# Graph network, middle passes: where ScalarE takes the deviation of a quad

**Profiler page.** How to read it: one execution, slowest core, us unless ns; L and a number is a source line. 1 busy time by engine, 2 the same in 40 slices (tenths; PEclk the granted TensorE clock), 3 DMA queues, 4 the chain that set the end, 5 groups by cost and what they waited for, 6 DMA issues and landing times. The chain is left out here.

```text
span 7598.5 us, 170019 instructions
## 1 busy us (share of the span) xinstructions
PE 6354.2 (84%) x41862; PEld 5335.9 (70%) x41862; DVE 5151.5 (68%) x18665; ACT 3590.8 (47%) x10102; POOL 4630.2 (61%) x3930
## 2 busy tenths in 40 slices
PE   8899999999979888888879888888889888888800
PEld 7788888888868666666678667777678667767600
DVE  4699999999968666666668544444478544444478
ACT  2577777777768322222268422222268322222255
POOL 2466656566522588888832588888822578888811
PEclk9999999999989889998889899989999888888955
DMA  8433333333367444444467544444467444444477
GB/s 260 137 67 75 71 70 71 72 71 70 72 192 253 115 71 73 72 72 73 72 183 256 126 74 75 75 74 75 73 200 256 109 73 75 73 75 74 72 250 263
DMA packets 693121, 866.71 MB, mean 114 GB/s; under 512 B 241146, under 2 KB 481502, under 8 KB 693046
## 3 DMA queue, kind: packets, MB, share of 16 engines
q0 software_dynamic: 363776, 514.66, 34.5%
q1 hardware_dynamic: 328982, 350.86, 16.1%
q10 hardware_dynamic: 288, 0.33, 0.0%
HBM read 446.67 MB, written 418.76 MB: 114 GB/s over the span
## 5 line engine op out<-in xcount | busy, mean ns | idle before, releaser
L770 PE MATMUL c_p_z<-s_c_same_b,s_c_mid 128*128 128x256 f32 x3528 | 1316.5, 460 | 324.7 <-DVE s_c_mid L734 321.9
L623 POOL DMA_INDIRECT base<-s_c_out,s_c_slot x784 | 1288.6, 1644 | 279.1 <-issue 236.6
L651 ACT COPY s_c_zt<-c_p_z 128x768 f32<-128x768 f32 x588 | 469.5, 799 | 2013.3 <-PE c_p_z L771 2013.3
L612 POOL DMA_INDIRECT s_c_rows<-table,s_c_from_index x1176 | 1183.2, 1006 | 386.7 <-issue 354.1
L289 POOL DMA_INDIRECT base<-a_out,a_slot x392 | 647.1, 1651 | 632.9 <-PE a_p_xd L471 453.7
L783 PE MATMUL c_p_out<-w_c_out,s_c_zt 128*128 128x160 f32 (+3 forms) x7056 | 1003.0, 295 | 2.3 <-ACT s_c_out L662 1.7
L770 PEld LDWEIGHTS c_p_z<-s_c_same_b,s_c_mid 128*128 128x128 f32 x3528 | 630.4, 223 | 492.9 <-DVE s_c_mid L734 448.7
L783 PEld LDWEIGHTS c_p_out<-w_c_out,s_c_zt 128*128 128x128 f32 x7056 | 965.6, 204 | 2.9 <-ACT s_c_out L662 2.0
L334 ACT ACTIVATE a_prod<-a_tb,a_attr 128x160 f32<-128x160 f32 x3136 | 936.6, 417 | 17.4 <-PE a_tb L456 17.3
L771 PEld LDWEIGHTS c_p_z<-s_c_same_a,s_c_mid 128*128 128x128 f32 x3528 | 798.1, 226 | 146.4
L1188 PE MATMUL n_p_o<-w_node_a,s_n_xta 128*128 128x256 f32 x2352 | 781.4, 414 | 43.5 <-ACT s_n_tout L1050 33.7
(11 more groups left out here) (146 smaller groups left out, 15395.3 us busy)
## 6 DMA issues: line engine op xcount, KB each, us to landing
s_n_src<-base SPq DMA_DIRECT2D x392, 320.0 KB, 3.2
base<-s_n_bout POOLq DMA_DIRECT2D x294, 320.0 KB, 2.5
table<-s_n_tout POOLq DMA_DIRECT2D x294, 320.0 KB, 3.3
s_c_target_row<-dst_row SPq DMA_DIRECT2D x294, 256.0 KB, 3.1
acc<-w_zeros SPq DMA_DIRECT2D x49, 648.0 KB, 3.4
s_n_agg<-acc SPq DMA_DIRECT2D x98, 324.0 KB, 3.6
f_src<-x_segments SPq DMA_DIRECT2D x98, 320.0 KB, 4.1
base<-f_bout POOLq DMA_DIRECT2D x98, 320.0 KB, 4.0
```

The source lines that it names most:

```text
L612: pool.indirect_dma_start(rows[:, j, t, :], None, table, bass.IndirectOffsetOnAxis(ap=from_index[:, c, 2 * r + t:2 * r + t + 1], axis=0)). ...
L623: pool.indirect_dma_start(acc, bass.IndirectOffsetOnAxis(ap=slot[:, j % 4, t:t + 1], axis=0), out[:, j % 2, t, :], None, compute_op=ALU.ad ...
L651: nc.scalar.copy(zt[:, j % 2, :, :].rearrange("p k e -> p (k e)"), p_z[j % 2][:, 0:6 * P]).then_inc(z_copied, 1)
L770: nc.tensor.matmul(z, mid[:, s, 1, k, :], same_b[:, s, :], start=True, stop=False)
```

**Old kernel.**

- time, median of 3 runs: 7598.29 us (7595.4 to 7599.62)
- the profiled execution: 7600.09 us, span 7598.5 us
- busy, whole span: PE 84%, DVE 68%, ACT 47%, POOL 61%
- busy in 2200 to 2250 us (first middle pass): PE 47.48 us, DVE 43.81 us, ACT 42.17 us of 50
- granted PE clock there, DMA: 1.00; 0.76 busy, 252 GB/s
- transfers of 320 KB, issue to landing: load 3.2 us, store of `base` 2.5 us, store of `table` 3.3 us

**Computes.**

```python
def _layernorm(x, axis=-1, eps=1e-05):
    m = jnp.mean(x, axis=axis, keepdims=True)
    v = jnp.var(x, axis=axis, keepdims=True)
    return (x - m) / jnp.sqrt(v + eps)
...
x = _layernorm(x + _L0_gnn_ref(x, edge_index, ...), axis=-1)
x = _layernorm(x + _L1_gnn_ref(x, node_vec1, src, dst, ...), axis=-1)
# inside a layer, per node (x0: 64 scalars, x1: 32 vectors, z = node_vec1):
s0, s1 = x0 @ W_sc0 * z / 8, einsum('nuc,uw->nwc', x1, W_sc1) * z / sqrt(32)   # self term
h0, h1 = x0 @ W_l1_0 * z / 8, einsum('nuc,uw->nwc', x1, W_l1_1) * z / sqrt(32) # rows that edges gather
```

**Patch.** In each step ACT takes the deviation of quad c+1, between the message rows and the copies of the transposes, where it took that of quad c+2 at the end of the step. Counted by quads, the square root comes one step boundary and four message rows later; its waits, operands and semaphores are as they were. The change is in `middle_pass`, in the ACT block.

```diff
             def step(i, c):
                 messages(quad(i, c - 2))
+                deviation(quad(i, c + 1))
                 copy_t(quad(i, c))
                 normalize_high(quad(i, c + 1))
-                deviation(quad(i, c + 2))
             node_turns(act, step)
```

**Effect.** Change in run time: -0.39%.

The changed kernel takes 7568.51 us (median of 6 runs, 7567.92 to 7571.96) against 7598.35 us before (6 runs): a ratio of 0.9961, 95% interval 0.9948 to 0.9974, or 29.8 us less. The forecast was 7,540 us with a range from 7,505 to 7,585 us: faster, as forecast, but by half of the 59 us that the sum gave.

A forecast was written before the change was run, and what follows sets the result against it. TensorE, waiting for ACT's first low message row, was taken to set the order. From 3.87 to 3.67 us a quad, 0.20 x 294 = 59 us saved, gave 7,540 us, range 7,505 to 7,585 us in 8 of 10 cases.

The forecast's parts named there:

- the sum: Three middle passes, 98 quads each: 0.20 us saved on each of 294 quads, 59 us in all.
- the wait of 0.50 us: End of ACT's step: deviation's wait for DVE's means, 0.50 us, leaves the path before the messages with the 0.30 us operation.
- some 0.1 us of an inner step of 3.69 us: Inside a turn: only some 0.1 us can go before the loop of products, high rows and low row closes.
- DVE's work would just fit: DVE's reciprocal waits for the later square root; 0.38 us of existing waiting lets about 3.5 us work a quad fit.
- the longer step at the head of each turn: Head of each turn of four: a longer step, held in the 3.87 us, should shrink but not vanish; no size given.
- 3.6 us inside a turn: Steps inside a turn: 3.69 us less some 0.1 us gives 3.6 us.
- the 26.6 us of the weight loads: TensorE ahead of its products: 26.6 us standing still over 65 quads, 0.41 us a quad, until ACT's first low row.
- The 3.87 us: Time a quad before the change, from a 250 us stretch of one middle pass; 294 quads take about 1,138 us.
- The way to a slower kernel: Late reciprocal delays normalized rows, TensorE also waits ahead of transposes: 0.1 us a quad more, 7,628 us; chance of slower 0.08.

**Why the prediction was right in direction and twice too large.**

**Main cause of the measured gain.** Before the change ACT ended each step with a square root that waits for DVE's means, and once in four steps the end of the loop's turn came right behind it, ahead of the message rows that free PE's product banks. The branch ran only once the square root had been released (2229.9 us, square root at 2229.84 us; the same in all 66 turns of the three passes), and the messages started 0.71 us after the square root, where inside a turn they started 0.20 us after it. That made the fourth step 4.12 to 4.19 us long; with the change it is 3.69 to 3.70 us. The fourth steps of the three middle passes fell by 27.6 us in sum, the passes as a whole by 25.1 us (1122.1 to 1097.0 us). Two runs show it. With the square root left ahead of the messages and only the turn's end moved ahead of it, still waiting 0.49 us a quad for the means, the kernel took 7575.65 us against 7592.73 us, 17 us less. With nothing moved in the kernel before and two turns in one loop iteration of ACT it took 7578.68 us, 14 us less, and within that kernel the step into a turn took 4.11 to 4.19 us with the end of ACT's loop in it and 3.75 to 3.83 us without. The changed kernel took 28 us less than a kernel before of 7592.47 us. The other 11 us came only with the square root and its wait behind the messages as well. Most of them lie at the turn too: with the square root ahead the fourth step was 3.75 to 3.90 us, with it behind 3.69 to 3.70 us, 7.6 us in sum over the passes; of the other steps the first ones give 6.0 us more and the third ones take back 4.9 us. There the trace shows a register operation more than in an inner step, held back until the square root was released; that it costs this time is read from the trace and not tested.

**That the wait of 0.50 us and the square root would leave the path in front of the messages was right, and worth next to nothing inside a turn.** The wait went from 32.0 us to 0.0 us in a 250 us stretch, and the inner steps of the first pass went from 3.81, 3.70 and 3.80 us to 3.77, 3.69 and 3.79 us.

**The failed step: that some 0.1 us of an inner step of 3.69 us could go.** Nothing of it did. I had taken the end of PE's fourth product from the timeline (2238.21 us) and held the 0.13 us up to ACT's next row (2238.34 us) for slack. After the change ACT waits for that product in every one of 66 quads, and its row still starts as late behind the end shown. The changed kernel, 2235 to 2236.5 us:

```profile
2235.15 0.33 PE L1189 MATMUL n_p_o<-w_node_b,s_n_xtb 128*128 128x64 f32 x2
...
2235.61 0.40 ACT L1047 ACTIVATE s_n_tout<-n_p_o,w_z_node 128x160 f32<-128x160 f32 x1 [0.25 <-PE n_p_o L1189]
...
2235.98 0.70 ACT L1050 ACTIVATE s_n_tout<-n_p_o,w_z_node 128x160 f32<-128x160 f32 x2
...
2236.43 0.19 PEld L1188 LDWEIGHTS n_p_o<-w_node_a,s_n_xta 128*128 128x128 f32 x1 [0.21 <-ACT s_n_tout L1050]
```

The product is shown to end at 2235.48 us (2235.15 + 0.33), and the row released by it starts at 2235.61 us: 0.13 us pass between the two with ACT idle, so this is hand-over from one engine to the other and not slack. The Trainium skill, page "Perfetto Trace Analysis", section "Summary: the profiler window per engine type", says the same of the view: a matmul's end in a profile is an estimate, and the passing on of the semaphore is not in it. The 0.13 us here agrees with that. In the shortest steps the loop closes as 2.97 us from PE's first weight load to ACT's row of tile 3 (2228.95 to 2231.92), 0.29 us to the row of tile 0 (2232.21) and 0.44 us to PE's next weight load (2232.65), 3.70 us in all. The kernel before had an inner step of 3.69 us: it was at this floor already. PE alone is not the floor, as its weight loads still stand idle for 0.22 us in such a step. The loop itself is read from waits and starts, and two runs meant to test it do not. With the row of tile 3 cut from 160 to 32 columns (7563.07 us against 7564.45 us) the next row started no sooner, since it waits for a self term of DVE that ended only 0.13 us ahead of it. With the low row moved ahead of the wait for the fourth product (7635.48 us) ACT and DVE waited for each other. So that PE and ACT alone set this floor is argued from the trace, and supported only by the run on DVE below.

**That DVE's work would just fit was nearly right.** DVE gave up 0.38 us a quad of waiting for the high rows and got 0.24 us of waiting for the square root. In the first and third pass it holds two steps of four at 3.77 to 3.79 us. In such a step above, the row of tile 0 starts 0.37 us after that of tile 3, where 0.29 us is usual; DVE's self term of tile 0, for which it waits, starts at 2235.51 us, lasts 0.35 us and ends 0.12 us ahead of it. With DVE's statistics of one tile cut to 32 of 160 columns these steps fell to 3.70 us in the first pass and the time from 7564.45 to 7555.78 us, while the 3.70 us steps stayed. The second pass has a step of 3.93 us in each turn that was 3.71 us before the change; with the short statistics it was 3.82 us, so DVE has a part in it, and the rest is open.

**That the longer step at the head of each turn would shrink but not vanish had the sign right and the weight wrong.** It had no term of its own in the sum, though it was the whole gain; 3.6 us inside a turn and 3.67 us in the mean leave 3.88 us for it, and it fell to 3.69 us. A row of the kernel before could have given its price: PE's products stood still for 8.4 us in 17 waits in 250 us, about one wait a turn, which over the 1122.1 us of the passes is an estimated 38 us. The prediction read the 26.6 us of the weight loads as idle time of TensorE; those waits come in every quad, and 15.1 us of them were still there after the change.

**The sum.** Forecast 0.20 us x 294 = 59 us, from 3.87 us a quad down to 3.67 us. The 3.87 us were read in the first pass alone; over three passes it was 1122.1 / 291 = 3.86 us, and it became 1097.0 / 291 = 3.77 us: 0.09 us a quad, not 0.20. The term that was mis-sized is the inner step. The sum began from one of 3.69 us, the shortest of three, and took it to 3.6 us; after the change the three were 3.75 us in the mean of the first pass, and 0.15 us on three steps of four is 0.11 us a quad, about the size of the miss. The range held because its slow end asked for only 13 us, and that the time fell into it is in part luck: the gain came from the step that the sum did not price. The way to a slower kernel, PE kept waiting ahead of its transposes, came only as 0.4 us in 250 us.

**What to carry to other kernels.**

When a loop has a few unrolled steps per turn, take the length of each step by its place in the turn before pricing a change: a mean hides that one of them pays for the branch. Count the waits in a row as well as adding them up: 17 waits in 64 quads point at something that happens once in four steps. Put the end of an engine's turn behind work that needs no late wait, so that the branch runs while the engine is still busy, and not behind an instruction that waits for another engine. And before a gap between a producer's shown end and a consumer's start is counted as slack, look for a place where the consumer is known to wait: the gap that remains there is the hand-over.

**What the runs showed of the hardware that had not been expected.**

- ACT's branch did not run ahead of a square root that was still waiting for another engine (branch at 2229.9 us, square root released at 2229.84 us after 0.46 us idle; 0.07 us between the two starts in all 66 turns), but did run ahead of instructions queued behind work that was not held up (branch at 2237.5 us, with normalizing from 2237.72 us on). The Trainium skill, "Perfetto Trace Analysis", section "Sequencer Loop", has control instructions carried out by the sequencer itself while engine instructions wait in a queue; the second case agrees with that, the first shows the sequencer held as well.
- With ACT's rows of 160 columns from PSUM queued behind each other, one starts 0.29 us after the other though each is shown as 0.39 us long (2237.74 to 2238.03 us in the kernel with short statistics, where no other engine held the second one back). The duration of such a row is not what it costs in a chain.
